# Attention stages reordered, layer norm scaled by GpSimd, group norm sums from batch-norm statistics

**Profiler page.** One profiled execution on the slowest core, in us unless ns is written; L12 is line 12 of the kernel. 1 busy time (PEld: TensorE's weight loads), 2 busy tenths in 40 slices (PEclk: granted clock), 3 DMA queues, 4 the chain that ended last, 5 costly groups with the idle time before them and its releaser, 6 DMA issues.

```text
span 1359.1 us, 25002 instructions
## 1 busy us (share of the span) xinstructions
PE 1218.3 (90%) x8358; PEld 724.3 (53%) x8358; DVE 921.0 (68%) x1940; ACT 582.9 (43%) x1111; POOL 131.8 (10%) x134
## 2 busy tenths in 40 slices
PE   5665999999999888989988599999999997999896
PEld 5663544544444466666665444454444455565554
DVE  4888666666666478788777666666666645767765
ACT  2332233233233566666555123323323346766762
POOL 4000000000000023333333300000000000000000
PEclk9886999999999899999999699999999998999998
DMA  9755444444444314355544374444444400233212
GB/s 162 157 115 206 136 129 122 135 132 123 131 134 112 48 28 138 121 143 143 143 96 96 107 263 129 126 132 131 125 130 134 127 23 1 96 143 142 98 48 96
DMA packets 141542, 163.07 MB, mean 120 GB/s; under 512 B 67536, under 2 KB 133328, under 8 KB 137504
## 3 DMA queue, kind: packets, MB, share of 16 engines
q1 hardware_dynamic: 140400, 161.80, 43.0%
q10 hardware_dynamic: 1072, 0.35, 0.2%
HBM read 135.94 MB, written 26.18 MB: 119 GB/s over the span
## 4 chain that ended last, share of the span: by engine, by line
issue 43%; PE 33%; DVE 19%; ACT 2%; POOL 2%; DMA 1%; DVEq 0%; POOLq 0%; ACTq 0%; SPq 0%
PE ps L638 18%; PE ps L623 3%; PE ps L616 3%; DVE zs L1100 2%; DVE xball L1298 2%; PE ps L693 2%; DVE zs L1204 2%; DVE xball L1352 2%; PE ps L784 2%; PE ps L719 2%; DVE sg L1070 2%; POOL rstd L550 2%; DVE var L1192 2%; DVE xball L1218 1%; DMA xs<-x 1%
## 5 line engine op out<-in xcount | busy, mean ns | idle before, releaser
L909 ACT ACTIVATE zs<-ps 127x448 f32 (+1 forms) x128 | 120.7, 943 | 431.1 <-PE ps L638 431.1
L638 PE MATMUL ps<-xs,tabs 128*128 128x432 f16 (+3 forms) x1344 | 251.5, 343 | 4.1 <-DVE xs L1151 3.2
L638 PE MATMUL ps<-xs,mb 128*128 128x432 f16 (+3 forms) x1344 | 249.7, 342 | 0.0
L1147 DVE CAST xs<-xs 128x448 f16<-128x448 f32 x128 | 50.4, 394 | 213.0 <-ACT xs L903 213.0
L638 PEld LDWEIGHTS ps<-xs,tabs 128*128 128x128 f16 x1344 | 126.7, 98 | 125.7 <-issue 18.5
L638 PEld LDWEIGHTS ps<-xs,mb 128*128 128x128 f16 x1344 | 126.4, 98 | 120.0 <-issue 21.4
L1131 DVE TENSOR_TENSOR xs<-zs,xs 128x448 f16<-128x448 f16 (+1 forms) x128 | 118.7, 927 | 19.4 <-DVE xs L1128 12.0
L784 PE MATMUL ps<-xball,ftb 128*128 128x448 f32 x224 | 109.6, 613 | 15.8 <-DVE ftb L1289 9.4
L1148 DVE TENSOR_REDUCE xsum<-xs 128x448 f32 (+1 forms) x128 | 115.3, 901 | 0.0
L719 PE MATMUL ps<-sg,mixT 128*128 128x448 f32 x224 | 109.6, 571 | 5.0 <-ACT sg L957 4.9
L550 POOL TENSOR_TENSOR rstd<-var,k 128x8 f32<-128x8 f32 x56 | 94.3, 1683 | 167.9 <-DVE var L1195 167.9
(11 more groups left out here) (151 smaller groups left out, 1519.8 us busy)
## 6 DMA issues: line engine op xcount, KB each, us to landing
xball<-x SPq DMA_DIRECT2D x20, 1568.0 KB, 9.3
tabs<-tabm_dram SPq DMA_DIRECT2D x64, 448.0 KB, 3.5
mb<-tabm_dram SPq DMA_DIRECT2D x64, 448.0 KB, 3.8
y<-xball SPq DMA_DIRECT2D x15, 1568.0 KB, 5.8
tabs<-tab_dram SPq DMA_DIRECT2D x64, 168.0 KB
mb<-tab_dram SPq DMA_DIRECT2D x64, 168.0 KB
xs<-x SPq DMA_DIRECT2D x8, 896.0 KB, 6.4
xs<-x SPq DMA_DIRECT2D x8, 672.0 KB, 5.4
```

The lines of the kernel that those rows point to most:

```text
L638: mm = nc.tensor.matmul(bank[:, cols(lo, hi)], tm[j][:, a, o:o + P], x2h[:, j % 2, b, cols(lo + d, hi + d)], start=(n_ == 0), stop=(n_ == ...
L909: nc.scalar.activation(channel(c)[0:VALID, :], ps[0:VALID, 2 + j % 2, 0:COLS], ACT.Copy).then_inc(conv_kept, 1)
```

**Starting point.**

- time, median of 3 runs: 1360.61 us (1360.53 to 1361.75)
- profiled execution, its own time: 1360.93 us
- its span in the profile: 1359.1 us
- mean granted clock of TensorE: 0.953
- TensorE busy: 1218.3 us (90%)
- VectorE busy: 921.0 us (68%)
- ScalarE busy: 582.9 us (43%)
- GpSimd busy: 131.8 us (10%)

**Task.**

```python
# block 1
x1 = layernorm_over_channels(x) * ln_g + ln_b
x2 = silu(dw3x3(x1))
s  = dw5x5(x2) + dw7x7_dilated2(x2) + dw1x9(x2) + dw7x1(x2)
s  = s * sigmoid(mean_pixels(x2) @ w_gate.T)
m  = einsum('oc,bchw->bohw', w_mix, s)
m  = groupnorm(m, 8 groups) * gn_g + gn_b
x  = x + 0.1 * (s + alpha * silu(m))
# block 2: channel attention, 8 heads
qkv = standardised(qkv_w) @ x + qkv_b
attn = softmax(l2norm(q) @ l2norm(k).T * temperature)
y = x + standardised(proj_w) @ (attn @ v) + proj_b
```

**Modification.** Four things:

- The layer norm prepared for the second half: ScalarE, after its square, also copies the centred bank to `zs` (which frees the bank for TensorE), and GpSimd multiplies `zs` in place by the reciprocal root. VectorE's normalising, and its factor of the pixel mask, are gone. The seven slots are spread otherwise over the step.
- Attention stages: on TensorE stages 4, 5, 8 and 9 are issued at groups 3, 4, 6 and 6; on VectorE stages 3, 4 and 5 come behind the skips of groups 2, 3 and 4, and stage 6 at group 5. ScalarE's tanh is at group 4.
- Group norm: no accumulating copies and no squares. VectorE takes `bn_stats` of each copied group of the mix in `mb`, merges them with `bn_aggr`, and adds the squared mean to the variance; the averaging matrix is scaled accordingly.
- The mix banks are released by ScalarE's copy, not by the squares.

```diff
--- before.py
+++ after.py
...
@@ -74,7 +71,7 @@
     k[:, K_SUM:K_SUM + P] = same(C)
-    k[:, K_GN:K_GN + P] = same(C // GN_GROUPS) / (C // GN_GROUPS * N)
+    k[:, K_GN:K_GN + P] = same(C // GN_GROUPS) / (C // GN_GROUPS)
     k[:, K_HEAD:K_HEAD + C] = np.where((i[:, None] % C) // (C // HEADS) == np.arange(C)[None] // (C // HEADS),
...
@@ -549,6 +548,12 @@
                                             op=ALU.pow).then_inc(rstd1_ready, 1)
+                    pool.wait_ge(rstd1_ready, n + 1)
+                    pool.wait_ge(zc_ready, n + 1)
+                    z = z_out(p, slot)
+                    scale = rstd1[0:VALID, n % 2, :].rearrange("p (r b) -> p r b", b=2)
+                    nc.gpsimd.tensor_tensor(out=z, in0=z, in1=scale.unsqueeze(3).to_broadcast([VALID, GRP, 2, C]),
+                                            op=ALU.mult).then_inc(z_ready, 1)
@@ -560,9 +565,9 @@
                         one_root(i - 1, 1)
-                        one_root(i - 1, 2)
                         if i < PAIRS:
                             group_root(h * PAIRS + i)
+                        one_root(i - 1, 2)
                         for slot in range(3, GROUPS):
@@ -688,7 +693,7 @@
                         if mo >= 2:
-                            pe.wait_ge(z_ready, (PAIRS + i - 1) * GROUPS + slot - 1)
+                            pe.wait_ge(zc_ready, mo - 1)
                         for rr in range(GRP):
@@ -712,10 +717,8 @@
                         before = g - len(mix_banks)
-                        if before in SQ_A:
-                            pe.wait_ge(squared_a, n * len(SQ_A) + SQ_A.index(before) + 1)
-                        if before in SQ_V:
-                            pe.wait_ge(squared_v, n * len(SQ_V) + SQ_V.index(before) + 1)
+                        if before >= 0:
+                            pe.wait_ge(mix_kept, n * GROUPS + before + 1)
                         nc.tensor.matmul(ps[:, mix_banks[g % len(mix_banks)], 0:PIX], mixT[:, :], sg[:, j % 2, :],
...
@@ -790,25 +790,25 @@
                             transposes(g)
-                        if back and g in (4, 5):
-                            attention(g)
+                        if back and g in (3, 4, 6):
+                            attention({3: 4, 4: 5, 6: 8}[g])
                         if front and g:
                             mix(g - 1)
-                        if g in (2, 4, 6):
+                        if g in (2, 4):
                             centre_next(g // 2 - 1)
-                        if back and g in (1, 2):
-                            attention({1: 0, 2: 2}[g])
-                    if back:
-                        attention(8)
+                        if back and g in (1, 2, 6):
+                            attention({1: 0, 2: 2, 6: 9}[g])
                     if front:
                         mix(GROUPS - 1)
+                    centre_next(2)
                     if back:
-                        attention(9)
                         final(0)
+                    if not front:
                         centre_next(3)
                     if front:
                         pe.wait_ge(gnstat, n + 1)
                         nc.tensor.matmul(gn_ps, gnavg, gst[:, 0:2], start=True, stop=True).then_inc(gn_ready, 1)
+                        centre_next(3)
                     if back:
@@ -945,7 +945,10 @@
                         act.wait_ge(ss_ready, m - 1)
-                        nc.scalar.activation(sq[:, mo % 2, :], ps[:, ONE_BANKS[mo % 2], :], ACT.Square).then_inc(sq_ready, 1)
+                        bank = ps[:, ONE_BANKS[mo % 2], :]
+                        nc.scalar.activation(sq[:, mo % 2, :], bank, ACT.Square).then_inc(sq_ready, 1)
+                        nc.scalar.activation(z_out(i - 1, slot).rearrange("p r b c -> p r (b c)"),
+                                             bank[0:VALID, :].rearrange("p (r n) -> p r n", r=GRP), ACT.Copy).then_inc(zc_ready, 1)
@@ -959,36 +962,32 @@
                         j = kk * GROUPS + g
-                        if g == 0 and n:
-                            act.wait_ge(gnstat, n)
                         if n:
                             act.wait_ge(y_ready, (n - 1) * GROUPS + g + 1)
                         act.wait_ge(mix_ready, n * GROUPS + g + 1)
                         bank = ps[:, mix_banks[g % len(mix_banks)], 0:PIX]
-                        nc.scalar.activation(mb[:, g * PIX:(g + 1) * PIX], bank, ACT.Copy,
-                                             accum_out=gsum[:, 0, g:g + 1]).then_inc(mix_kept, 1)
-                        if g in SQ_A:
-
-                            nc.scalar.activation(bank, bank, ACT.Square,
-                                                 accum_out=gsum[:, 1, g:g + 1]).then_inc(squared_a, 1)
+                        nc.scalar.activation(mb[:, g * PIX:(g + 1) * PIX], bank, ACT.Copy).then_inc(mix_kept, 1)
                     for g in range(GROUPS):
                         if front:
                             gated(g)
-                        if back and g == 5:
+                        if front and g and g != GROUPS - 1:
+                            keep_mix(g - 1)
+                        if back and g == 4:
                             act.wait_ge(max_ready, prev + 1)
                             nc.scalar.activation(ex[:, :], lg[:, :], ACT.Tanh,
                                                  bias=sm[:, 0:1]).then_inc(tanh_ready, 1)
-                        if front and g:
-                            keep_mix(g - 1)
-                        if g in (2, 4, 6):
+                        if g in (2, 4):
                             square_next(g // 2 - 1)
                         if back and g == GROUPS - 1:
                             act.wait_ge(wpa_ready, prev + 1)
                             nc.scalar.activation(wpa[:, :], small[:, S_WPA:S_WPA + C], ACT.Copy).then_inc(wpa_kept, 1)
+                        if front and g == GROUPS - 1:
+                            keep_mix(g - 1)
                     if front:
                         keep_mix(GROUPS - 1)
+                    square_next(2)
                     square_next(3)
@@ -1184,28 +1183,18 @@
-                        if h + 1 == HALVES or not back:
+                        if h + 1 == HALVES or (i - 1) * GROUPS + slot < 0:
                             return
                         mo = (i - 1) * GROUPS + slot
                         m = PAIRS * GROUPS + mo
+                        if mo >= 2:
+                            dve.wait_ge(rstd1_ready, mo - 1)
                         dve.wait_ge(sq_ready, m + 1)
                         v.tensor_reduce(var1[:, mo % 2, :], sq[:, mo % 2, :].rearrange("p (q c) -> p q c", c=C), AX_X,
                                         ALU.add).then_inc(ss_ready, 1)
                         dve.wait_ge(ss_ready, m + 1)
                         v.tensor_scalar(var1[:, mo % 2, :], var1[:, mo % 2, :], C * EPS_LN, None,
                                         ALU.add).then_inc(var1_ready, 1)
-
-                    def normalise_next(slot):
-                        mo = (i - 1) * GROUPS + slot
-                        if h + 1 == HALVES or mo < 0:
-                            return
-                        dve.wait_ge(rstd1_ready, mo + 1)
-                        scale = rstd1[0:VALID, mo % 2, :].rearrange("p (r b) -> p r b", b=2)
-                        v.scalar_tensor_tensor(
-                            out=z_out(mo // GROUPS, mo % GROUPS),
-                            in0=ps[0:VALID, ONE_BANKS[mo % 2], :].rearrange("p (r b c) -> p r b c", r=GRP, b=2),
-                            scalar=pixmask[0:VALID], in1=scale.unsqueeze(3).to_broadcast([VALID, GRP, 2, C]),
-                            op0=ALU.mult, op1=ALU.mult).then_inc(z_ready, 1)
@@ -1218,13 +1207,10 @@
-                    def mix_square(g):
+                    def mix_stats(g):
                         dve.wait_ge(mix_kept, n * GROUPS + g + 1)
-                        bank = ps[:, mix_banks[g % len(mix_banks)], 0:PIX]
-
-                        v.scalar_tensor_tensor(out=bank, in0=bank, scalar=1.0, in1=mb[:, g * PIX:(g + 1) * PIX],
-                                               op0=ALU.mult, op1=ALU.mult,
-                                               accum_out=gsum[:, 1, g:g + 1]).then_inc(squared_v, 1)
+
+                        v.bn_stats(mstat[:, g * 6:(g + 1) * 6], mb[:, g * PIX:(g + 1) * PIX]).then_inc(mstat_ready, 1)
@@ -1302,27 +1288,30 @@
                         attention(0)
+                    sums_next(-1)
                     for g in range(GROUPS):
-                        if back and g:
-                            attention(g)
+                        if back and g in (1, 2, 5):
+                            attention({1: 1, 2: 2, 5: 6}[g])
                         if front:
                             skip(g)
-                            if g in SQ_SLOT:
-                                mix_square(SQ_SLOT[g])
+                            if g >= 2:
```

(44 more changed lines are left out.)

**Effect.** Change in run time: +0.75%.

The kernel after takes 1373.36 us (median of 4 runs, 1371.59 to 1373.52) where the kernel before takes 1361.18 us beside it: 12.2 us slower by these medians, and the ratio over the runs is 1.0075, 95% interval 1.0055 to 1.0095. 1347 us was forecast.

A forecast was written before the change was run, and what follows sets the result against it. TensorE, busy 33.0 of 37 us a step in the first half and 22.5 of 25 in the second, left at most about 4 and 2.8 us; 8 times 1.5 plus 8 times 0.2 won 13.6 us: 1347 us, range 1330 to 1362.

The forecast's parts named there:

- The statistics cost 0.6 us each, and make VectorE 2.3 us heavier in the second half: VectorE ahead of the group norm: seven statistics estimated at 0.6 us each (4.2 us), leaving it 2.3 us heavier there.
- The attention order takes that back, -0.2 us a step: Second-half attention steps: more TensorE work to hide the attention chain, against VectorE's 2.3 us; that half at -0.2 us a step.
- The first half wins 1.5 us a step: First-half attention steps, eight of about 37 us: lighter VectorE and better-hidden attention chain should win 1.5 us each.
- 2.9 us less work on VectorE a step: First half: VectorE loses normalisations (5.2 us) and squares (2.3 us), gains statistics (4.2 us) and merging (about 0.4 us).
- GpSimd's root and product take 20 us of 37 and hide: First-half steps: seven roots of 1.69 us with products of about 1.2 us (estimate) on GpSimd stay hidden.
- 1.5 us a step in the second half and nothing in the first, 1372 us: Opposite case: statistics clearly above 0.6 us make VectorE late at the group norm, adding 1.5 us; slower given 0.16.

**Why the prediction was wrong.**

**The main cause.** The group norm's statistics put more work on VectorE than the squares had asked of it, in the front part of each step (from the end of the Gram matrix to the end of the group norm's sums), where TensorE waits for VectorE, and the new order of the attention stages did not give that time back. Seven statistics of 0.62 us, a merge of 0.34 us and a product of 0.22 us replace three squares of 0.62 us with their reads of 0.14 us and a sum of 0.17 us; ScalarE's four squares went, from an engine that had room. In a step of the second half VectorE's work ahead of the group norm rose from 11.33 to 13.67 us, and that part of the step from 14.39 to 16.33 us, with TensorE waiting 1.25 us for the softmax and 1.00 us for the group norm's sums. The part behind it stayed at 12.26 us. The seven steps of the second half make 10.95 of the 12.5 us lost. With the statistics alone put into the kernel before, it became 2.0% slower (ratio 1.0203, 1.0166 to 1.0239); with the squares put back in the kernel after, the loss was gone (1.0007, 0.9986 to 1.0028); with four of the seven statistics left out, a step of the second half took 28.25 us instead of 29.75 us.

In the second half the statistics are not the only change that costs. Its shortest whole steps, at a granted clock of 0.99 or 1.00, took 27.80 us before, 29.13 us with the statistics alone, 29.5 us with the new order and the squares, and 29.75 us with both. Either change alone loses most of that time.

**"The statistics cost 0.6 us each, and make VectorE 2.3 us heavier in the second half": right.** They took 0.616 to 0.618 us, and the work rose by 2.34 us.

**"The attention order takes that back, -0.2 us a step": the step that failed.** The new order was taken for more cover of the attention chain. It issues TensorE's stages a group earlier, while most of VectorE's stages keep their place in its program: behind the skip of group 2 is the same place as ahead of the skip of group 3. So TensorE comes to them too early. In a step of the second half it waited 0.66 us for the spread norms, with a mix and transposes queued behind, and still 1.25 us for the softmax (1.15 us before); the 0.59 us for the projected matrix went, and 1.00 us for the group norm's sums came. The fifth of VectorE's seven skip operations started 8.08 us into the front part instead of 7.02 us. With the new order and the squares, seven steps of the second half took 208.56 us, 10.2 us more than before: VectorE had its old work (11.25 us) but idled 1.3 us for a copy of ScalarE that was late by TensorE's wait, and 1.0 us for ScalarE's last squares. With the statistics in, the idle time ahead of that skip was 0.67 us: part of it is filled by their work, so the two changes together lose hardly more than either. So what undoing one of them gives back in the second half is no measure of it: putting the squares back gave only 0.7 us there. Putting the old order back made the kernel slower, 1385.26 us, but in the second half by TensorE's clock: its one step at 0.99 took 29.13 us, less than the 29.75 us of the kernel after, and those at 0.93 to 0.96 took up to 31.4 us. TensorE's waits for VectorE sum to 3.3 us in that step (0.30, 1.53, 0.59 and 0.86 us) and to 3.5 us in one of the kernel after (0.30, 0.66, 0.24, 1.25 and 1.00 us): the new order moved them about, and what it gave there was a clock that stayed at 1.00.

**"The first half wins 1.5 us a step": the seven steps measured 1.7 us longer instead.** The normalising did leave VectorE, and with the squares the seven steps were 9.4 us shorter than before (247.34 against 256.79 us). Some 3.8 us of these 9.4 are TensorE's clock (an estimate: six whole steps of before took 224.2 us, and six like its one step at 1.00, 36.74 us, would take 220.4 us); at 1.00 a step is 0.8 us shorter (35.96 us), about half of the 1.5 us. The statistics took 11.2 us back, where 2.9 us less work on VectorE a step had been put down: its busy time in a step is 30.5 us against 30.1 us in the steps at a clock of 0.95 before. The sum left out that 2.3 us of the normalising's time come back as slow operations beside GpSimd's product (next point), and that the statistics lie ahead of the group norm, where TensorE now waited 0.87 us a step for the sums (3.5 us in four steps).

**"GpSimd's root and product take 20 us of 37 and hide": the time was right, the hiding not.** The product took 1.13 us and GpSimd was busy 21.0 us of 37.5. But two VectorE operations of the attention chain that lie beside a product took 0.96 and 0.91 us instead of 0.29 and 0.20 us, and the small operation behind each of the layer norm's sums 0.28 us in the mean instead of 0.17 us. With the product cut to one channel they were back, VectorE was busy 28.2 instead of 30.5 us in a step, and the seven steps were 6.7 us shorter in a single run. The Trainium skill, "SBUF — State Buffer", section "SBUF: two separate sides", says that VectorE and GpSimd share a pair of ports as an exclusive lock, and that VectorE operations in a two-port mode or with two inputs in SBUF fall under it. The trace agrees: the product of two SBUF tiles started 0.06 us after GpSimd's and ended 0.15 us after it, while VectorE's skips, which take one of their inputs from PSUM, kept their mean of 0.68 us.

**"1.5 us a step in the second half and nothing in the first, 1372 us": the opposite case is what came** (1373.36 us), but not by its condition, that a statistic costs clearly more than 0.6 us. It needed only the forecast cost, and an order that took with new waits what it gave.

What stays open: which of the moved stages costs most where the squares are kept, and how much of the loss is the amount of VectorE's work and how much its place at the end of the front part. Moving the stage that TensorE waited for first one matmul later was tried only with the statistics, and won 0.27 us a step. Leaving out four statistics took away work and freed the end of the front part at once.

**What to carry to other kernels.**

Price a change on the engine that limits the stretch that it lies in, and against the share of that stretch: some 2.3 us of work more on an engine that was busy 11.3 of 14.4 us became 1.3 us of time by itself and 1.95 us with the new order. Moving a stage earlier on the engine that consumes its input, with the engine that produces it left as it was, put 0.66 us of waiting ahead of independent work here; in programs of fixed order the early stage blocks all behind it. Compare steps at the same granted clock before putting a difference down to work. Test two bundled changes alone as well as undone, as each can cost the time that the other would have cost. Look, where work is moved to GpSimd, at what VectorE does beside it: an operation of 0.29 us took 1.13 us here.

**What was not expected of the hardware.**

TensorE's granted clock differed with small changes of order. The kernel before ran five of its steps of the first half at 0.95 with TensorE busy up to 34.0 of 37.6 us, and one at 1.00 with 32.7 of 36.7 us; the kernel with the new order and the squares ran them at 1.00 and in 36.0 us. With the old order and the statistics, TensorE was busy 3.0 of 6 us at the end of the front part, and the next 4 us were granted 0.55 and 0.60; such steps took 30.9 us, one at 0.99 29.1 us. So where 3.0 us of waits were followed by the slower clock, the step was 1.8 us longer.

The waiting between VectorE and GpSimd went both ways: in the kernel after, a product of GpSimd that lay beside VectorE's skip sums took 1.48 us instead of 1.04 us, and one of those skip sums 0.87 us instead of 0.67 us.
